# An attention and mixture-of-experts kernel: TensorE's expert places in a loop of eight, one shared piece later, sums between the shared downs

## What was changed

TensorE's expert places are written out eight times in a loop that runs over places 0 and 8, with a place's number in a register; the other engines keep their nests of 16. The 32nd shared up piece goes to bank 6 and stands behind the fourth list; the wait for its silu moves to the expert's down. The sums of groups 0 and 1 stand between the third and the fourth quarter of the shared downs, the two clock-keeping matmuls ahead of the sums go away, and VectorE adds the two choices of group 2 as well as of group 3.

```diff
--- before.py
+++ after.py
@@ -32,6 +32,7 @@
 SHIFT = tuple(32 - sum(BITS[:k + 1]) for k in range(len(BITS)))
 PAIRS = 2 * NT
 HALF_UPS = 32
+LATE_UPS = 1
 EARLY_UPS = 4
 BEFORE_SEARCH = 14
 PER_DIGIT = 2
@@ -40,6 +41,8 @@
 ZEROED = 32
 AHEAD = 4
 LISTS_AHEAD = 4
+UNROLLED = 8
+ADDED_BY_VECTOR = (2, 3)
 IN_SECOND = 4
 SCALED = (1, 2)
 BY_SCALAR = 2
@@ -236,7 +239,7 @@
 
         P_BANK, BASE_BANK = (4, 4, 7), 7
         G_BANK, U_BANK = (1, 2), (3, 5)
-        UP_BANK = [3, 5, 6, 7, 0, 1, 2, 4] + [(3, 5, 0, 1)[u % 4] for u in range(HALF_UPS - 8)]
+        UP_BANK = [3, 5, 6, 7, 0, 1, 2, 4] + [(3, 5, 0, 1)[u % 4] for u in range(HALF_UPS - 8 - LATE_UPS)] + [6] * LATE_UPS
 
 
         GATE_PARTS, GATE_BANK = ((0, 3), (3, 4)), (2, 4)
@@ -313,6 +316,18 @@
 
         counts_from_start = (s_gt, s_dst, s_yc, s_y1, s_gtc, s_eg, s_ed, s_tok, s_tok0, s_tkf, s_G)
 
+        def repeated(eng, n, body):
+
+            def from_(i, k):
+
+                with eng.If(i + k < n):
+                    body(i + k, k % AHEAD)
+                    if k + 1 < UNROLLED:
+                        from_(i, k + 1)
+
+            with eng.Fori(0, E - UNROLLED + 1, UNROLLED) as i:
+                from_(i, 0)
+
         def only(eng, n, j):
 
             return eng.If(n > j) if j > 1 else nullcontext()
@@ -1081,10 +1096,12 @@
 
             end_stats(0), end_stats(1)
 
-            q = group(B - 1, True)
             dv.wait_ge(s_yl[1], 32)
-            v.tensor_tensor(y[:, q, :], y[:, q, :], y[:, NT + q.start:NT + q.stop:2, :], ALU.add).then_inc(s_y3, 1)
-            end_stats(2), end_stats(3), residual(0), residual(1)
+            for b in ADDED_BY_VECTOR:
+                q = group(b, True)
+                v.tensor_tensor(y[:, q, :], y[:, q, :], y[:, NT + q.start:NT + q.stop:2, :], ALU.add).then_inc(s_y3, 1)
+            residual(0)
+            end_stats(2), end_stats(3), residual(1)
 
             dv.wait_ge(s_r[3], 3 * B - 2)
             for i, t in enumerate(group_tiles(B - 1, True)):
@@ -1294,9 +1311,10 @@
             ups(done_ups + 5, done_ups + 6)
             with pe.If(n > 2):
                 prefixes(2, 0)
-            ups(done_ups + 6, HALF_UPS)
+            ups(done_ups + 6, HALF_UPS - LATE_UPS)
             with pe.If(n > 3):
                 prefixes(3, 1)
+            ups(HALF_UPS - LATE_UPS, HALF_UPS)
 
             def transpose_gathered(j, k):
                 pe.wait_ge(s_gat[k], gathered(j, k))
@@ -1317,6 +1335,7 @@
 
             def expert_down(j, k):
                 pe.wait_ge(s_yc, j + START)
+                pe.wait_ge(s_sil, HALF_UPS)
                 for hb in range(HB):
                     pe.wait_ge(s_eg, 2 * j + hb + 1 + START)
                     for m in (0, 2, 1):
@@ -1325,41 +1344,43 @@
                                          w2e[:, k, hb, :], start=m == 0 and hb == 0, stop=m == 1 and hb == HB - 1)
                 last.then_inc(s_ed, 1)
 
-            pe.wait_ge(s_sil, HALF_UPS)
+            pe.wait_ge(s_sil, HALF_UPS - LATE_UPS)
 
             transpose_gathered(0, 0)
 
             def expert(j, k):
                 expert_up(j, k)
-                if j + LISTS_AHEAD < E:
-                    with only(pe, n, j + LISTS_AHEAD):
-                        prefixes(j + LISTS_AHEAD, k + LISTS_AHEAD)
-                if j + 1 < E:
-                    with only(pe, n, j + 1):
-                        transpose_gathered(j + 1, (k + 1) % AHEAD)
+                with pe.If(j + LISTS_AHEAD < n):
+                    prefixes(j + LISTS_AHEAD, k + LISTS_AHEAD)
+                with pe.If(j + 1 < n):
+                    transpose_gathered(j + 1, (k + 1) % AHEAD)
                 expert_down(j, k)
 
-            places(pe, n, expert)
+            repeated(pe, n, expert)
             pe.wait_ge(s_eg, 2 * n + START)
             pe.wait_ge(s_w2m, 1)
-            for c in range(4):
+            def downs(c):
                 for k in range(SU):
                     pe.wait_ge(s_gu, SU * c + k + 1)
                     for t in range(4 * c, 4 * c + 4):
                         down(t, k)
-            keep_clock(2, 2)
-
-            for g in range(B):
-                choices = 2 if g < B - 1 else 1
-                if g < B - 1:
+
+            def sums(g):
+                choices = 1 if g in ADDED_BY_VECTOR else 2
+                if g in ADDED_BY_VECTOR:
+                    pe.wait_ge(s_y3, ADDED_BY_VECTOR.index(g) + 1)
+                else:
                     pe.wait_ge(s_yl[g // 2], 32)
-                else:
-                    pe.wait_ge(s_y3, 1)
                 for i, t in enumerate(group_tiles(g, True)):
                     for c in range(choices):
                         last = t_.matmul(bank[SUM_BANK[g]][:, 128 * i:128 * i + 128], ident, y[:, c * NT + t, :],
                                          start=False, stop=i == 3 and c == choices - 1)
                 last.then_inc(s_sum, 1)
+
+            downs(0), downs(1), downs(2)
+            sums(0), sums(1)
+            downs(3)
+            sums(2), sums(3)
 
 
 _INS = ["L0_attn_x", "L0_ffn_gate_w", "L0_ffn_gate_b", "L0_ffn_ew1", "L0_ffn_ew3", "L0_ffn_ew2",
```

## The computation

```python
def ffn(x, gate_w, gate_b, ew1, ew3, ew2, sw1, sw3, sw2):
    flat = x.reshape(-1, 128)
    logits = flat @ gate_w
    scores = softmax(logits, -1) + gate_b
    _, topi = top_k(scores, 2)
    weights = take_along_axis(logits, topi, -1)
    def per_expert(gid, w1, w3, w2):
        match = topi == gid
        assigned = match.any(-1)
        w_tok = sum(where(match, weights, 0.0), -1)
        vals, idx = top_k(where(assigned, w_tok, -inf), 320)
        y = (silu(flat[idx] @ w1) * (flat[idx] @ w3) @ w2)
        return idx, y * where(assigned[idx], vals, 0.0)[:, None]
    idxs, ys = vmap(per_expert)(arange(16), ew1, ew3, ew2)
    out = zeros_like(flat).at[idxs.reshape(-1)].add(ys.reshape(-1, 128))
    shared = vmap(lambda w1, w3, w2: silu(flat @ w1) * (flat @ w3) @ w2)(sw1, sw3, sw2)
    return out + shared.mean(0)

x = x + layernorm(dilated_attention(layernorm(x)))
x = x + layernorm(ffn(layernorm(x), ...))
```

## Where the time went without the edit

| | |
|---|---|
| median of 3 runs | 142.98 us (142.17 to 143.62) |
| profiled execution | 143.26 us, span 141.4 us, mean granted TensorE clock 0.965 |
| PE busy | 117.9 us (83%) |
| DVE busy | 94.3 us (67%) |
| ACT busy | 58.7 us (42%) |
| POOL busy | 58.9 us (42%) |

### Its profile

The page is one execution under the profiler, slowest core; times in us unless marked ns, Lnnn a source line. Parts: engine busy times, 40 slices in busy tenths (PEclk is TensorE's granted clock), DMA queues, the critical chain, the costliest instruction groups (busy, mean ns, idle before and its releaser), DMA issues.

```text
span 141.4 us, 2794 instructions
## 1 busy us (share of the span) xinstructions
PE 117.9 (83%) x872; PEld 91.2 (65%) x875; DVE 94.3 (67%) x468; ACT 58.7 (42%) x160; POOL 58.9 (42%) x85
## 2 busy tenths in 40 slices
PE   6995999999999989988967499999964999998100
PEld 2335985786888767865745267756745999998000
DVE  0199499994899899897989736782419910039940
ACT  0338577773599534343432324445430000003660
POOL 7066046658991000000017877877558100007830
PEclk9999999999999999999999999999997799999955
DMA  3993000000393700000057622751120195000066
GB/s 91 223 334 90 0 0 0 5 2 0 136 355 130 282 4 5 0 0 5 2 151 215 180 47 58 143 66 53 37 61 16 11 350 238 0 0 0 0 148 148
DMA packets 11446, 12.66 MB, mean 90 GB/s; under 512 B 1580, under 2 KB 9390, under 8 KB 11426
## 3 DMA queue, kind: packets, MB, share of 16 engines
q1 hardware_dynamic: 8162, 7.02, 16.2%
q0 software_dynamic: 1472, 3.64, 9.7%
q10 hardware_dynamic: 1792, 1.77, 4.2%
HBM read 7.54 MB, written 5.05 MB: 89 GB/s over the span
## 4 chain that ended last, share of the span: by engine, by line
PE 60%; DVE 18%; issue 6%; ACT 5%; DMA 3%; POOL 3%; ACTq 1%; POOLq 0%; DVEq 0%
PE bank L1211 11%; PE bank L1169 7%; PE bank L1174 7%; PE bank L1102 5%; PE bank L1324 4%; DMA x_in<-in_L_attn_x 3%; PE bank L1314 3%; PE bank L1315 3%; PE bank L1129 3%; PE bank L1189 3%; DVE gu L1030 3%; PE bank L1144 3%; PE bank L1120 3%; PE bank L1360 3%; POOL rstd L440 2%
## 5 line engine op out<-in xcount | busy, mean ns | idle before, releaser
L440 POOL TENSOR_TENSOR rstd<-var,half 128x4 f32<-128x4 f32 x16 | 17.0, 1062 | 34.3 <-DVE var L718 26.5
L486 POOL DMA_INDIRECT xg<-htab,tok x13 | 13.1, 1011 | 32.6 <-DVE tok L996 29.2
L623 ACT ACTIVATE gu<-bank 128x256 f32<-128x256 f32 x32 | 13.8, 442 | 19.4 <-PE bank L1174 19.3
L1169 PE MATMUL bank<-hT,w1s 128*128 128x256 f32 x64 | 20.3, 399 | 0.0
L1174 PE MATMUL bank<-hT,w3s 128*128 128x256 f32 x64 | 19.6, 387 | 0.0
L1211 PE MATMUL bank<-w2m,gu 128*128 128x128 f32 x128 | 16.0, 292 | 3.0 <-DVE gu L1030 3.0
L1211 PEld LDWEIGHTS bank<-w2m,gu 128*128 128x128 f32 x128 | 15.9, 208 | 3.1 <-issue 3.1
L1102 PE MATMUL bank<-idle 128*128 128x512 bf16 x60 | 16.0, 418 | 1.4 <-DVE idle L724 1.3
L511 POOL DMA_INDIRECT ytab<-ye,dst x13 | 13.8, 1059 | 5.9 <-issue 3.0
L564 ACT ACTIVATE xn<-bank,shift,rstd 128x128 f32<-128x128 f32 x12 | 4.5, 456 | 25.0 <-POOL shift L556 25.0
L624 ACT ACTIVATE upc<-bank 128x256 f32<-128x256 f32 x32 | 13.7, 444 | 0.0
(11 more groups left out here) (168 smaller groups left out, 217.9 us busy)
## 6 DMA issues: line engine op xcount, KB each, us to landing
ytab<-zeros POOLq DMA_DIRECT2D x8, 256.0 KB, 4.0
htab<-h SPq DMA_DIRECT2D x4, 264.0 KB, 2.8
y<-ytab ACTq DMA_DIRECT2D x2, 512.0 KB, 5.8
y<-ytab SPq DMA_DIRECT2D x2, 512.0 KB, 6.9
out<-x_in SPq DMA_DIRECT2D x7, 128.0 KB, 2.6
cst<-in_constants SPq DMA_DIRECT2D x1, 661.5 KB, 6.4
w1e<-in_L_ffn_ew SPq DMA_DIRECT2D x5, 128.0 KB, 2.2
w3e<-in_L_ffn_ew SPq DMA_DIRECT2D x5, 128.0 KB, 2.4
```

The costliest lines, as they stand in the source:

```text
L440: g_.tensor_tensor(rstd[k][:, q], var[k][:, q], half[:], ALU.pow).then_inc(s_r[k], 1)
L486: g_.indirect_dma_start(out=xg[:, place, :], out_offset=None, in_=htab[:, :], in_offset=bass.IndirectOffsetOnAxis(ap=rows_at, axis=0), bou ...
L623: s_.activation(gu[:, at, half_], bank[UP_BANK[u]][:, 0:256], ACT.Silu)
L1169: t_.matmul(bank[UP_BANK[u]][:, 0:256], w1s[:, k // HB, 128 * (k % HB):128 * (k % HB) + 128], hT[:, at:at + 256], start=True, stop=True)
```

## Forecast, written ahead of the run

The prediction took TensorE to set the end where the change acts. Its terms, 2.9 + 0.8 - 1.9 + 0.7, summed to +2.5 us, so 145.5 us, range 140.8 to 149.0.

## On the chip

New time over old: 0.9606, so faster.

The kernel after took 137.54 us (median of 10 runs, 137.13 to 138.86), the kernel before 143.64 us (10 runs); the ratio is 0.9606, 95% interval 0.9565 to 0.9647. The profiled execution of the kernel after took 137.75 us, its span 135.8 us, 5.6 us less than before's. 145.5 us was forecast, with a range of 140.8 to 149.0: wrong in sign.

A forecast was written before the change was run, and what follows sets the result against it.

The forecast's parts named there:

- the hole: TensorE's wait of 2.97 us behind the last expert, taken as fetching far code after the jump over eleven unused bodies.
- two such jumps of 2.9 us: In TensorE's loop of eight, the last two jumps each pay a fetch, where one was paid before: +2.9 us.
- the size of a fetch packet (16 KB): Instruction queue packets of 16 KB, against eight bodies of some 40 KB, cited for a fetch of far code.
- way to the other side: Behind the experts, nearer jumps find code loaded, wait and half-clock start shrink, moved sums count fully: 139.5 us; faster 0.20.
- Registers, +0.8 us: In TensorE's experts, places held in registers add some ten small instructions an expert, mostly hidden: +0.8 us over five.
- Fewer passes and no wait for the add, -1.9 us: At TensorE's end, 8 passes, the wait before them and clock keeping go (1.16, 0.49, 0.38 us): -1.9 us.
- A longer tail, +0.7 us: At the end, the third group's power step still stands before the fourth's in GpSimd's queue: +0.7 us.
- The late piece, 0: Before the experts, the late shared piece costs and brings nothing, as the first transposes wait for gathered rows.

## Review

### Why the prediction was wrong

**The main cause.** The kernel became 6.1 us faster (143.64 to 137.54), most of it by TensorE's shorter way out of its expert places. The loop of eight alone, put into the kernel before, took 138.7 against 143.6 us; the full change with the old nest put back took 141.6 against 137.5. In the traces the wait behind the last expert fell from 2.98 to 0.32 us, and the 128 passes of shared downs behind it from 16.1 to 14.5 us, since TensorE's granted clock stayed at 1.00, its full 2.4 GHz (before, the first 4.1 us of the downs ran at a mean of 0.62, a mixture with 1.2 GHz). The profile of the kernel before puts that wait down to VectorE's product, but with the loop alone, and VectorE's program unchanged, TensorE started 1.07 us before VectorE's next product. So it was not waiting for VectorE.

**The step that failed.** I read the hole rightly as the price of the way out over eleven unused bodies, and then charged the loop with two such jumps of 2.9 us (back over eight bodies, and out over eight), +2.9 us net. The trace after shows 0.32 us of idle time for all three jumps, out over three bodies, back, and out over eight: -2.65 us. The number of written-out places decides it and not the form of the code, as two runs show: the same loop with sixteen places in its body had a hole of 2.87 us and took 141.3 us; the old nest cut to eight places had none and took 138.3 us. Eleven bodies to jump over, in code of sixteen, cost about 2.9 us; three, and eight inside the loop, left at most 0.3 us. Whether the distance of the jump or the length of the whole code decides, no run tells, as both changed together. I had taken the size of a fetch packet (16 KB) for the size of what lies ready, and had no row that showed a jump of eight bodies paying. That the price is a fetch is not shown either: the instruction queue moved eight packets of 16 KB with the hole as without it, so its rows show no fetch that belongs to the hole alone. The forecast's way to the other side, 139.5 us with a chance of 0.20 for faster, names what came: the nearer jumps cheap and the slow start gone.

The Trainium skill, page "Runtime: NRT & Kernel Launch", section "Instruction fetch mechanics", says that a taken branch to a target outside the current window of two pages forces a fetch before execution can go on, that code comes in blocks of 16 KiB (256 instructions), and that TensorE's instruction memory is larger than the other engines' (128 KiB against 32). With these figures and my count of 70 instructions a body, eight bodies are some 35 KB and sixteen some 70 KB (estimates). By two pages of 16 KiB the skip of all eight bodies would have paid, and the 0.32 us measured here doesn't agree. That the loop of eight fits into 128 KiB agrees with the 0.32 us, but sixteen bodies would fit too, and their exit paid 2.9 us. So neither figure settles it, and no run here shows where TensorE's boundary lies.

**The term left out.** The forecast priced the wait but not the clock behind it, which it named only on the other side. Losing the wait also gave 1.57 us in the downs. In the run with the nest put back the slow start cost more, 13.6 instead of 11.0 us for 96 passes, with a wait of 2.8 us: one wait, a price of 1.6 us in one execution and 2.6 in another. The one execution of the kernel before at 140.24 us, 3.4 us below its median, had a mean granted clock of 0.978, as the kernel after has (0.972 to 0.982). No trace of it is kept, but it fits a hole without the slow clock behind it. Against it, the four faster executions with the loop alone (median 138.46) gain 1.8 us, so a large part of the 4.9 us between the medians may be the clock; this split is an inference.

**Registers, +0.8 us.** In the experts 0.0 was measured: the five took 24.51 us before and 24.50 after, as the small instructions hide behind the matmuls. At the exit they and the second pass cost about 0.5 us: with the old nest cut to eight places, the first down started 98.15 us behind the first input, against 98.69 with the loop. The wait for the loaded results took that up, and the median was no lower (138.3 against 137.5 us).

**Fewer passes and no wait for the add, -1.9 us.** The three rows of this term add up to 2.03 us, and to 1.86 from start to start. Right in kind: sums 7.17 to 5.63 us and 0.21 for the clock keeping, 1.75 together. But TensorE now came to the first sums before the results were loaded and waited 1.26 us. The chain of waits of the kernel after runs through that load:

```profile
108.32 2.52 DMA ytab<-ye,dst
...
111.43 5.10 DMA y<-ytab
116.57 3.84 PE bank L1376 x32
```

So further speed of TensorE between the experts and those sums would buy nothing there. With the moved sums put back behind all downs the kernel took 139.2 us, 1.6 more than with them between: VectorE's statistics and adds then came too late, and TensorE waited 2.27 us for them.

**A longer tail, +0.7 us.** Measured 0.0: from the last sum to the end 10.05 us before, 10.03 after. The fourth group's power did wait longer in GpSimd's queue, but it ran faster. Chain of the kernel after (start us, us):

```profile
126.57 1.02 POOL rstd L455
...
128.63 0.97 POOL rstd L455
```

It began 2.86 us behind the last matmul (125.77) instead of 2.44, and took 0.97 instead of 1.42 us. Timeline of VectorE before:

```profile
133.04 1.28 DVE L1080 TENSOR_TENSOR x_in<-xn,x 128x512 f32<-128x512 f32 x2
```

and after:

```profile
127.89 0.68 DVE L1095 TENSOR_TENSOR x_in<-xn,x 128x512 f32<-128x512 f32 x1
```

Before, the power (133.79) ran beside VectorE's adds of two inputs; after, VectorE was done at 128.57, before it began. The Trainium skill, page "GPSIMD Engine Reference", section "1. Specifications", has GpSimd share its SBUF interface with VectorE and contend with instructions of two SBUF inputs; the trace agrees, at 1.42 against 0.97 us. So do the other six power steps of the two traces: 1.37 and 1.38 us where VectorE adds two SBUF inputs, 1.01 to 1.05 us elsewhere, though no run took an add away alone.

**The late piece, 0.** Right: with the piece put back in front, two of four executions took 137.8 us, within 0.3 us of the kernel after, and the other two 140.3 and 143.3 at mean granted clocks of 0.970 and 0.946. The first transposes began 73.53 us behind the first input, against 73.87.

**What stays open.** The kernel after's trace has its first input 0.78 us earlier than before's, and the other kernels' traces lie from 5.57 to 6.69 us, with no edit there. How much of the 6.1 us is this start, no run here tells. The remainder behind the loop (141.6 for the full change with the old nest, against 143.6) was split only by the traces, not by a run of the vector adds alone. In the three traces with the hole TensorE's first down starts 1.56 to 1.59 us behind VectorE's first product, though it doesn't need it; what ties the two ends of the holes together is open.

### What to carry to other kernels

Where a number known only at run time ends a nest of written-out bodies, look at the first instruction behind it: a hole of about 3 us can be the price of the way out, whatever engine the profile names as its releaser, and here eight written-out bodies in place of sixteen took it away, in a loop or not. Price such a wait with the clock that it costs TensorE behind it. And before summing gains of an engine, look for the next arrival on its path: here loads landing at 116.5 us took back 1.26 us.

### What I had not expected of the hardware

A loop's jumps over eight bodies on TensorE, forward and back, left 0.32 us of idle time, while VectorE, still with its nest of sixteen, had a hole of 2.56 us in the same execution; that this one is its exit too was not tested by a run. Much the same wait (2.8 to 3.0 us) cost the following downs 1.6 us in one kernel and 2.6 in another: the granted clock behind it had a mean of 0.62 over 4.1 us in the one and 0.50 over 4.7 us, then 0.85, in the other.
